# Weighing expert rows while they leave PSUM, adding them by accumulating gathers, and loading each block's tokens by a transposing DMA

## The chip, the cores and the metric

The kernel runs on one core of one Trainium2 chip. The metric is the device time of one execution in microseconds (us). Engines are named as in the profile: PE is TensorE, with its weight loads (PEld) on a line of their own, DVE is VectorE, ACT is ScalarE, POOL is GpSimd, SP is SyncE. A "q" behind an engine's name is its instruction queue issuing a DMA or waiting.

## The reference

One layer of masked graph attention and one layer with eight experts, over 4096 nodes of 256 numbers, in float32:

```python
q, k, v = xn @ Wq.T, xn @ Wk.T, xn @ Wv.T              # xn = layernorm(x)
scores = where(adj.T, q @ k.T, -1e30)
x = x + where(adj.T, softmax(scores, axis=1), 0) @ v

xn = layernorm(x)
weights, indices = top_k(xn @ gate_w.T, 2)             # 2 of 8 experts per node
weights = softmax(weights)
for e in range(8):
    y = (silu(xn @ w1[e].T) * (xn @ w3[e].T)) @ w2[e].T     # 256 -> 768 -> 256
    out = out + combine[:, e:e + 1] * y                # the weight, or 0
x = x + out
```

## The kernel before

Matrix products run on TensorE in float16, each operand split in a high and a low half, with three products (high*high, high*low, low*high) for each float32 one.

**Attention (`attention`).** 16 blocks of 256 queries, each in 8 steps of 512 keys. TensorE computes `scores` and, some ten steps behind, the product with the values; VectorE adds the mask, takes the maximum, subtracts it and makes the low half; ScalarE makes the mask (`make_mask`) and the exponentials. Spread over the steps `g` of later blocks, the finished block gets its second layernorm and its gate: `choose` (VectorE) takes the two best experts of each of its 256 nodes, `put_down` computes the row of `xs_d` that each (node, expert) pair gets, and `scatter` (GpSimd) writes the node's normalised row, high and low half in float16, to both places. `xs_d` in device memory has a region for each expert. When all is scattered, `pad` fills each region's last block with zeros, and a short chain of VectorE writes for each of `NB` = 39 blocks of 256 rows its expert (`eid`) and its first row (`row0`). For the combine, VectorE keeps both logits and ScalarE takes the exponential of their difference (`e_top`). A barrier ends the stage.

**Experts (`experts`).** All engines walk through the 39 blocks `b`, three to a turn of the loop (`passes`; the first and the last turn are written out). In a block the 768 hidden numbers come in six chunks `hc` of 128. For each chunk TensorE does `first` (12 matmuls for w1 and w3, into one of three `ps_ab` buffers), ScalarE `silu`, VectorE `hidden` (the product), ScalarE `high` and VectorE `low` (the halves), and two chunks later TensorE does `second` (6 matmuls, into `ps_y`). SP loads the block's 256 rows (`x_rows`, 256 KB, L1204); at `hc` = 3 of the block before TensorE transposes them by eight identity matmuls into `ps_t` (L1298), and ScalarE (`x_high`) and VectorE (`x_low`) copy them to `xs_t`. At `hc` = 2 of the next block ScalarE evicts `ps_y` (`y_out`, L1385) and writes it to `ys_d` (L1388). TensorE reads the next block's expert from `eid` into a register once a block. GpSimd meanwhile splits the weights of experts 0 to 7 into halves in SBUF; expert 0's w1 and w3 are split by ScalarE (L1372) and VectorE (L1441) at the stage's start.

**The combine.** Ahead of its first `hidden`, VectorE computes for each node the two rows of `ys_d` that hold its results, the smaller (`y_at[:, 0]`) and the larger, and the weights in that order (`which` to `mix`, L1477 to L1494). When the blocks of experts 0 to 6 are written (`limits[0]`), the SBUF of the first experts' weights is free: GpSimd gathers the low rows into `y_low` by 32 indirect DMAs of 128 rows (L1253); the nodes come in 8 parts of four such tiles. It weighs and adds the parts in `EARLY` itself (L1259, L1264), then waits for the blocks of all experts (`limits[1]`) and gathers the high rows (L1270). VectorE, behind its last block, does the rest of `EARLY` and `LATE`, and ScalarE weighs and GpSimd adds the parts in `SHARED` (L1276, L1282). SP loads the attention's result `x1_d` beside it and stores each finished part to `out` (L1214).

## Time and profile before

| | |
|---|---|
| median of 3 runs | 1357.47 us (1356.19 to 1359.05) |
| the profiled execution | 1355.62 us, span 1353.7 us |
| busy: PE, DVE, ACT, POOL | 1246.9, 957.1, 693.0, 400.8 us |
| attention stage | to about 815 us |
| 39 expert blocks | 829 to 1324 us |
| behind the last block | 1324 to 1353.7 us |
| DMA | 108.24 MB, mean 80 GB/s |

The span runs from the first to the last instruction of the profiled execution; its own time is 1.9 us longer. A line of a timeline has the start, the duration, the engine and line, the operation with its operands, and in brackets how long the engine stood before it and who ended that. Matmuls are pipelined, so a duration of 0.27 us stands beside starts that are 0.11 us apart: the step from start to start is what a matmul costs.

### The profile page before, as it was taken

Reading aid. Unit: us, or ns where it says so; the run is one execution under the profiler, and the core shown is the slowest. Engines: PE = TensorE matmul, PEld = TensorE weight load, DVE = VectorE, ACT = ScalarE, POOL = GpSimd, SP = SyncE. Lnnn points to the kernel's source line nnn. Section 1 sums busy time; section 2 is a strip of 40 time slices with the busy share of each in tenths; the row PEclk is TensorE's granted clock in tenths of the full one; section 3 lists DMA queues with packets and bytes.
Section 4 is the critical chain, followed back from the end, with each engine's and each line's share of the span. In section 5 each row is a group of like instructions: output and inputs, shape, how many; then the busy total and the mean of one; then the engine's idle time right before and its main releaser. Section 6 shows DMA issues by size and latency. Waiting matters only on the chain. (4 is left out here: it accounts for less than half of the span.)

```text
span 1353.7 us, 32852 instructions
## 1 busy us (share of the span) xinstructions
PE 1246.9 (92%) x11620; PEld 1093.6 (81%) x11621; DVE 957.1 (71%) x1785; ACT 693.0 (51%) x1090; POOL 400.8 (30%) x316
## 2 busy tenths in 40 slices
PE   2899999999999999999999854999999999999990
PEld 1788888888888888888888743888888888888880
DVE  5789999999999999999999965333333333333334
ACT  2746666666666666666666532343343444434342
POOL 3500001220122112211221355999920000002787
PEclk7999999999999999999999986999999999999996
DMA  9611002020031030200310315544411111112735
GB/s 321 208 31 34 17 9 87 32 82 21 25 94 32 9 87 32 83 20 25 94 33 9 102 59 167 156 136 161 132 40 45 46 39 39 46 39 92 233 91 190
DMA packets 99606, 108.24 MB, mean 80 GB/s; under 512 B 6144, under 2 KB 91392, under 8 KB 99520
## 3 DMA queue, kind: packets, MB, share of 16 engines
q1 hardware_dynamic: 77776, 60.84, 14.8%
q0 software_dynamic: 10048, 34.87, 8.0%
q10 hardware_dynamic: 11696, 11.27, 2.5%
q8 instruction: 67, 1.10, 0.3%
q14 instruction: 19, 0.16, 0.0%
HBM read 67.64 MB, written 39.32 MB: 79 GB/s over the span
## 5 line engine op out<-in xcount | busy, mean ns | idle before, releaser
L1454 DVE SCALAR_TENSOR_TENSOR ps_ab<-act_a,ps_ab 128x256 f32<-128x256 f32 x234 | 100.3, 429 | 296.4 <-ACT act_a L1392 296.2
L583 PE MATMUL ps_out<-val_hi,p_hi 128*128 128x257 f16 x1024 | 281.1, 275 | 5.0 <-DVE x_io L856 4.1
L556 PE MATMUL ps_scores<-qT_hi,kT_lo 128*128 128x256 f16 x1024 | 279.0, 273 | 0.0
L556 PE MATMUL ps_scores<-qT_lo,kT_hi 128*128 128x256 f16 x1024 | 279.0, 272 | 0.0
L583 PE MATMUL ps_out<-val_hi,p_lo 128*128 128x257 f16 x1024 | 279.0, 272 | 0.0
L556 PE MATMUL ps_scores<-qT_hi,kT_hi 128*128 128x256 f16 x1024 | 279.0, 272 | 0.0
L583 PE MATMUL ps_out<-val_lo,p_hi 128*128 128x256 f16 x1024 | 277.4, 271 | 0.0
L1310 PE MATMUL ps_ab<-xs_t_hi,w_hi 128*128 128x256 f16 x936 | 256.1, 274 | 2.6 <-DVE xs_t_lo L1448 2.6
L1310 PE MATMUL ps_ab<-xs_t_lo,w_hi 128*128 128x256 f16 x936 | 255.9, 273 | 0.0
L1310 PE MATMUL ps_ab<-xs_t_hi,w_lo 128*128 128x256 f16 x936 | 255.9, 273 | 0.0
L1392 ACT ACTIVATE act_a<-ps_ab 128x256 f32<-128x256 f32 x234 | 89.7, 383 | 290.9 <-PE ps_ab L1310 290.9
L743 ACT ACTIVATE e_sb<-t_sb,scales 128x1024 f32<-128x1024 f32 x128 | 147.1, 1149 | 167.7 <-DVE t_sb L987 167.7
L426 POOL TENSOR_SCALAR rstd<-mv 128x2 f32<-128x2 f32 x16 | 16.0, 997 | 599.6 <-DVE mv L869 599.6
L705 ACT ACTIVATE mask<-stage 128x1024 bf16<-128x1024 uint8 x128 | 135.0, 1055 | 78.5 <-DVE t_sb L1006 66.4
L1006 DVE TENSOR_TENSOR t_sb<-ps_scores,mask 128x1024 f32<-128x1024 f32 x128 | 155.3, 1213 | 4.7 <-PE ps_scores L556 3.7
L996 DVE TENSOR_TENSOR p_lo<-e_sb,p_hi 128x1024 f16<-128x1024 f32 x128 | 155.7, 1216 | 0.9 <-issue 0.6
L987 DVE TENSOR_TENSOR t_sb<-t_sb,m_row 128x1024 f32<-128x1024 f32 x128 | 155.4, 1214 | 0.3
L747 ACT ACTIVATE p_hi<-t_sb,scales 128x1024 f16<-128x1024 f32 x128 | 145.0, 1133 | 0.0
L1326 PE MATMUL ps_y<-w_hi,h_hi 128*128 x468 | 127.9, 273 | 7.1 <-ACT h_hi L1403 3.6
L1326 PE MATMUL ps_y<-w_hi,h_lo 128*128 x468 | 127.5, 273 | 0.0
L1326 PE MATMUL ps_y<-w_lo,h_hi 128*128 x468 | 127.5, 272 | 0.0
L958 DVE TENSOR_TENSOR run_max<-run_max,t_sb 128x1024 f32<-128x1024 f32 x96 | 117.1, 1220 | 2.2
(202 smaller groups left out, 2254.7 us busy)
## 6 DMA issues: line engine op xcount, KB each, us to landing
stage<-in_adj SPq DMA_DIRECT2D x64, 256.0 KB, 5.3
stage<-in_w_t POOLq DMA_DIRECT2D x21, 768.0 KB, 5.1
ys_d<-zero SPq DMA_DIRECT2D x6, 1664.0 KB, 14.5
x_rows<-xs_d SPq DMA_DIRECT2D x39, 256.0 KB, 2.7
ys_d<-y_sb ACTq DMA_DIRECT2D x39, 256.0 KB
t_sb<-in_x SPq DMA_DIRECT2D x8, 512.0 KB, 8.5
x_io<-in_x SPq DMA_DIRECT2D x16, 256.0 KB, 3.0
x_d<-x_io SPq DMA_DIRECT2D x16, 256.0 KB, 2.1
```

What stands on the lines that cost most here:

```text
L556: last = pe.matmul(ps_s[n % 2][:, s, :], kT[a][:, c, kt * P:(kt + 1) * P], q_t[w][:, r, c, :], start=(i == 0), stop=(i == len(terms) - 1))
L583: last = pe.matmul(ps_o[q][:, 0:width], (p_hi, p_lo)[a][:, slot, s * QB + q * P:s * QB + (q + 1) * P], val[w][:, kt, 0:width], start=(g == ...
L705: act.activation(mask[:, n % 2, :].rearrange("p (s q) -> p s q", s=KT), adj_sb[:, g, :, h * QB:(h + 1) * QB], ACT.Copy, scale=BIG, bias=-B ...
L743: act.activation(e_sb[:, (n - SUB_LAG) % 2, :], t_sb[:, slot, :], ACT.Exp, scale=col(EXP_SCALE)).then_inc(s_exp, 1)
L747: act.activation(p_hi[:, (n - SUB_LAG) % RING, :], t_sb[:, slot, :], ACT.Exp, scale=col(EXP_SCALE)).then_inc(s_phi, 1)
L958: dve.tensor_tensor(run_max[:, :], before, t_sb[:, n, :], ALU.max).then_inc(s_max, 1)
L987: dve.tensor_tensor(part, part, row, ALU.subtract).then_inc(s_sub, 1)
L996: dve.tensor_tensor(p_lo[:, (n - LO_LAG) % RING, :], e_sb[:, (n - LO_LAG) % 2, :], p_hi[:, (n - LO_LAG) % RING, :], ALU.subtract).then_inc ...
L1006: dve.tensor_tensor(t_sb[:, n, :], ps_s[n % 2][:, :, :].rearrange("p s q -> p (s q)"), mask[:, n % 2, :], ALU.add).then_inc(s_evac, 1)
L1310: last = pe.matmul(ps_ab[hc % BU][:, i, :], w_all[w][:, bass.ds(e, 1), i, at:at + P].rearrange("p e n -> p (e n)"), xs_t[a][:, n % BU, c, ...
L1326: last = pe.matmul(ps_y[q][:, 0:D], h_w[a][:, hc % BU, q * P:(q + 1) * P], w_all[w][:, bass.ds(e, 1), 2, hc * D:(hc + 1) * D].rearrange("p ...
L1454: dve.scalar_tensor_tensor(hid[hc % BU], act_a[:, hc % BU, :], H_SCALE, ps_ab[hc % BU][:, 1, :], ALU.mult, ALU.mult).then_inc(s_hid, 1)
```

## The change

- **Weights travel with the rows.** Each row of `xs_d` gets 32 more float16 places (1,088 B in place of 1,024): the exponentials of its eight logits less the largest, and of its sorted logits. ScalarE computes them in the attention stage (`gate_weights`, at `g` = 3) in place of the kept logits and of `e_top`. In the experts VectorE makes from them a column of weights per block (`row_weights`, at `hc` = 2), and `y_out` scales by it while it evicts `ps_y`, so the rows of `ys_d` are already weighted.
- **The combine** is then two additions. GpSimd loads each part of `x1_d` and gathers the low and then the high rows on top of it, with DMAs that add to their destination. It waits for just the blocks that a part needs (`need`, from running row counts kept for every part) and starts when expert 6's first block is written. VectorE's, ScalarE's and GpSimd's arithmetic at the end is gone. The index chain (`combine`) moves from ahead of block 0 into blocks 19 and 20.
- **Tokens** come by a transposing DMA on SP's queue straight into `xs_both` (whose halves are `xs_t`), a second small DMA loads the weights' part (`x_extra`). TensorE's transposes, `x_high`, `x_low` and `ps_t` are gone.
- TensorE's and VectorE's walk through the blocks is written out for all 39 in place of the loop.

```diff
-    xs_d = nc.dram_tensor("xs_d", (E * REGION, 2 * D), fp16, kind="Internal").ap()
+    xs_d = nc.dram_tensor("xs_d", (E * REGION, D + EXTRA // 2), u32, kind="Internal").ap()
...
+            def gate_weights(b, r):
+
+                act.wait_ge(s_pick, b * 5 + 2)
+                act.activation(less_max[:, :], top[:, :, 0:1].rearrange("p q k -> p (q k)"), ACT.Copy, scale=-1.0
+                               ).then_inc(s_less_max, 1)
+                act.wait_ge(s_less_max, b + 1)
+                for q in range(QT):
+                    extra = rows[:, r, q, ROW:FULL].bitcast(fp32)
+                    act.activation(extra[:, 0:E], logits[:, q, :], ACT.Exp, bias=less_max[:, q:q + 1])
+                    last = act.activation(extra[:, E:2 * E], top[:, q, :], ACT.Exp, bias=less_max[:, q:q + 1])
+                last.then_inc(s_ex, 1)
 
...
+                if g == 3 and alive(b - 3):
+                    gate_weights(b - 3, (n // GROUPS + 1) % 2)
...
+                    if not before_start(b - 1):
+                        dve.wait_ge(s_ex, b)
...
+                    if r == 1:
+                        dve.wait_ge(s_place, b + 1)
+                        dve.tensor_copy(kept["counts"][:, pair, :], next_row[0:1, None, :])
...
+                here = xs_d[bass.ds(at, TB), :]
+                extra = here[:, ROW // 2:].rearrange("(q p) r -> p q r", p=P)
+                tokens = here.bitcast(fp16)[:, 0:ROW]
+                sp.compute_val(extra.offset * 4)
                 if not (isinstance(it, int) and it == 0):
-                    sp.wait_ge(s_tps, b - BU + 1)
-                sp.dma_start(x_rows[:, n, :, :], src).then_inc(s_xr[n], 16)
+                    sp.wait_ge(s_ab, (b - BU + 1) * HC)
+                    sp.wait_ge(s_y_scale, b - BU + 1)
+                sp.dma_start_transpose(xs_both[:, n, :, :], tokens).then_inc(s_xr[n], 16)
+                sp.dma_start(x_extra[:, n, :, :].bitcast(u32), extra).then_inc(s_xe[n], 16)
...
+            for i in range(PARTS):
+                sp.wait_ge(s_high_in[i], 16 * PW)
...
+            pool.wait_ge(s_need, 1)
+
+            def blocks_written(i, k):
+
+                n = pool.value_load(need[0:1, i, k:k + 1], min_val=1, max_val=NB)
+                pool.compute_val(n * 16)
+                pool.wait_ge(s_rows, 1)
+                pool.wait_ge(s_ys, n * 16)
+
+            def own_rows(i):
+                if i == 0:
+                    blocks_written(i, 0)
+                pool.dma_start(x1_sb[:, tiles(i), :], x1_t[:, tiles(i), :]).then_inc(s_x1_in[i], 16)
+
+            def add_rows(i, k):
+                blocks_written(i, k)
+                if k == 0:
+                    pool.wait_ge(s_x1_in[i], 16)
+                else:
+                    pool.wait_ge(s_low_in[i], 16 * PW)
+                for t in range(i * PW, (i + 1) * PW):
+                    pool.indirect_dma_start(x1_sb[:, t, :], None, ys_d,
+                                            bass.IndirectOffsetOnAxis(ap=y_at[:, k, t:t + 1], axis=0),
+                                            compute_op=ALU.add).then_inc((s_low_in, s_high_in)[k][i], 16)
+
+            own_rows(0)
...
+                if i + 1 < PARTS:
+                    own_rows(i + 1)
+                add_rows(i, 0)
+            for i in range(PARTS):
+                add_rows(i, 1)
...
-            def transposes(n, b):
-
-                if not is_first(b):
-                    pe.wait_ge(s_txhi, b)
-                    pe.wait_ge(s_txlo, b)
-                for h in range(2):
-                    dst = ps_t[h][:, :].bitcast(fp16)
-                    for c in range(DC):
-                        for q in range(TBT):
-                            at = c * TB + q * P
-                            last = pe.transpose(dst[:, at:at + P],
-                                                x_rows[:, n % BU, q, h * D + c * P:h * D + (c + 1) * P], ident16[:, :])
-                last.then_inc(s_tps, 1)
...
-                pe.wait_ge(s_txhi, b + 1)
-                pe.wait_ge(s_txlo, b + 1)
+                pe.wait_ge(s_xr[n], it * 16 + 16)
...
-                    if hc == AHEAD and not is_last(b):
-                        pe.wait_ge(s_xr[(n + 1) % BU], (it + (n + 1) // BU) * 16 + 16)
-                        transposes(n + 1, b + 1)
                 if n == BU - 1 and not is_last(b):
-                    pe.reg_mov(carried[0], held[BU])
-                    pe.reg_mov(carried[1], held[BU - 1])
-
-            passes(pe, step)
+                    held[0], held[-1] = held[BU], held[BU - 1]
+
+            for it in range(PASSES):
+                for n in range(BU):
+                    step(n, it)
             for hc in range(HC - S2_LAG, HC):
                 second(NB - 1, hc, held[BU - 1])
...
-            def x_high(b, n):
-                act.wait_ge(s_tps, b + 1)
-                act.activation(xs_t[0][:, n % BU, :, :], ps_t[0][:, :].bitcast(fp16)[:, 0:DC * TB]
-                               .rearrange("p (c q) -> p c q", c=DC), ACT.Copy).then_inc(s_txhi, 1)
-
-            def y_out(b):
+            def y_out(b, n):
 
                 act.wait_ge(s_y_ps, b + 1)
+                act.wait_ge(s_y_scale, b + 1)
                 if not is_first(b):
                     act.wait_ge(s_ys, b * 16)
                 for q in range(TBT):
-                    last = act.activation(y_sb[:, q, :], ps_y[q][:, 0:D], ACT.Copy, scale=Y_INV)
+                    last = act.activation(y_sb[:, q, :], ps_y[q][:, 0:D], ACT.Copy, scale=y_scale[:, n % BU, q:q + 1])
                 last.then_inc(s_y, 1)
                 act.wait_ge(s_y, b + 1)
                 act.dma_start(ys_v[:, bass.ds(b * TBT, TBT), :], y_sb[:, :, :]).then_inc(s_ys, 16)
...
+            def row_weights(b, n, it):
+
+                dve.wait_ge(s_xe[n % BU], (it + n // BU) * 16 + 16)
+                if not (isinstance(it, int) and it == 0 and n < BU):
+                    dve.wait_ge(s_y, b - BU + 1)
+                e = dve.value_load(eid[0:1, bass.ds(b, 1)], min_val=0, max_val=E - 1)
+                extra = x_extra[:, n % BU, :, :]
+                dve.tensor_scalar(gate_sum[:, 0, :], extra[:, :, E + 1:E + 2].rearrange("p q k -> p (q k)"), 1.0, None,
+                                  ALU.add).then_inc(s_gate_sum, 1)
+                dve.wait_ge(s_gate_sum, b * 2 + 1)
+                dve.reciprocal(gate_sum[:, 1, :], gate_sum[:, 0, :]).then_inc(s_gate_sum, 1)
+                dve.wait_ge(s_gate_sum, b * 2 + 2)
+                dve.scalar_tensor_tensor(y_scale[:, n % BU, :],
+                                         extra[:, :, bass.ds(e, 1)].rearrange("p q k -> p (q k)"), Y_INV,
+                                         gate_sum[:, 1, :], ALU.mult, ALU.mult).then_inc(s_y_scale, 1)
+
...
+            def combine(i):
+
+                if i == 0:
+                    link(dve.tensor_tensor(which[:, :, :], flat_kt(chosen)[:, :, None].to_broadcast(per_choice),
+                                           expert_ids[:, None, :].to_broadcast(per_choice), ALU.is_equal))
+                if i == 1:
+                    link(dve.tensor_tensor(which[:, :, :], which[:, :, :], delta[:, None, :].to_broadcast(per_choice),
+                                           ALU.mult))
+                if i == 2:
+                    link(dve.tensor_reduce(flat_kt(y_row), which[:, :, :], axis=AX.X, op=ALU.add))
+                if i == 3:
+                    link(dve.tensor_tensor(flat_kt(y_row), flat_kt(y_row), flat_kt(place), ALU.add))
+                if i == 4:
+                    dve.tensor_tensor(y_at[:, 0, :], y_row[:, 0, :], y_row[:, 1, :], ALU.min)
+                    dve.tensor_tensor(y_at[:, 1, :], y_row[:, 0, :], y_row[:, 1, :], ALU.max).then_inc(s_rows, 1)
+
+
+                if i == 5:
+                    link(dve.tensor_tensor(need_f[:, :, :], kept["counts"][:, :, E - 2:E],
+                                           delta[0:1, None, E - 2:E].to_broadcast([1, PARTS, TOP]), ALU.add))
+                if i == 6:
+                    link(dve.tensor_scalar(need_f[:, :, :], need_f[:, :, :], 1.0 / TB,
+                                           (TB - 1.0) / TB - 0.5 + 0.5 / TB, ALU.mult, ALU.add))
+                    link(dve.tensor_scalar(need_f[:, :, :], need_f[:, :, :], ROUND, ROUND, ALU.add, ALU.subtract))
+                    dve.tensor_copy(need[:, :, :], need_f[:, :, :]).then_inc(s_need, 1)
...
-
-            passes(dve, step)
+                    if hc == AHEAD - 1:
+                        row_weights(b, n, it)
+                    if 0 <= b - NB // 2 < 2:
+                        combine((b - NB // 2) * HC + hc)
```

## Rows read from the trace of the kernel before

**Rows 1.** Windows: engine busy time in us (instructions), clock, DMA share, GB/s
```profile
60.00:720.00 660.00, 658.05 (x6151) 582.13 (x6152) 622.32 (x930) 406.98 (x409) 97.28 (x75) 1.00 0.15 43
...
1000.00:1200.00 200.00, 199.57 (x1861) 174.01 (x1859) 77.78 (x208) 81.65 (x241) 0.00 (x0) 1.00 0.13 42
```

**Rows 2.** Chain of waits between the stages: start us, us, what
```profile
823.88 4.70 DVE w_lo L1441 x2
...
829.14 2.93 DVE which L1477
...
836.05 0.20 DVE mix L1494
```

**Rows 3.** Timeline of PE, ramp: start us, us, engine, line, op, out<-in
```profile
825.76 1.04 PE L1298 MATMUL ps_t<-ident,x_rows 128*128 128x128 f16 x8 [18.63 <-DMA x_rows<-xs_d]
829.39 0.39 PE L1310 MATMUL ps_ab<-xs_t_hi,w_hi 128*128 128x256 f16 x1 [2.60 <-DVE xs_t_lo L1448]
...
832.77 0.33 PE L1310 MATMUL ps_ab<-xs_t_lo,w_hi 128*128 128x256 f16 x1
...
837.94 0.28 PE L1326 MATMUL ps_y<-w_hi,h_hi 128*128 x1 [2.76 <-ACT h_hi L1403]
```

**Rows 4.** Timeline of PE inside an expert block
```profile
1053.73 0.27 PE L1310 MATMUL ps_ab<-xs_t_hi,w_lo 128*128 128x256 f16 x1
1054.01 0.28 PE L1326 MATMUL ps_y<-w_hi,h_hi 128*128 x1
...
1054.70 0.61 PE L1298 MATMUL ps_t<-ident,x_rows 128*128 128x128 f16 x8
1055.15 0.27 PE L1310 MATMUL ps_ab<-xs_t_hi,w_hi 128*128 128x256 f16 x1
...
1058.97 0.27 PE L1326 MATMUL ps_y<-w_hi,h_lo 128*128 x1
1059.21 0.28 PE L1310 MATMUL ps_ab<-xs_t_hi,w_hi 128*128 128x256 f16 x1
```

**Rows 5.** Timeline of ScalarE: the writes of blocks 27 and 38
```profile
1189.04 0.38 ACTq L1388 DMA_DIRECT2D ys_d<-y_sb  x1
...
1324.17 0.38 ACTq L1388 DMA_DIRECT2D ys_d<-y_sb  x1
```

**Rows 6.** Timeline of POOL at the end
```profile
1241.61 0.80 POOL L1251 DMA_DIRECT2D w_lo<-x_d  x1 [251.28 <-DMA ys_d<-y_sb]
...
1337.52 0.95 POOL L1270 DMA_INDIRECT w_lo<-ys_d,y_at  x1 [0.30 <-issue]
...
1343.08 4.63 POOL L1282 TENSOR_TENSOR w_lo<-w_lo 128x1024 f32<-128x1024 f32 x2
```

**Rows 7.** Timeline of SP at the ramp
```profile
823.06 18.73 SPq L1204 DMA_DIRECT2D x_rows<-xs_d  x5
```

**Rows 8.** DMA issues: count, KB each, median us from issue to landing
```profile
x_rows<-xs_d SPq DMA_DIRECT2D x39, 256.0 KB, 2.7
...
out<-w_lo SPq DMA_DIRECT2D x8, 512.0 KB, 4.2
...
w_hi<-ys_d,y_at POOLq DMA_INDIRECT x48, 3.1
...
t_sb<-in_wv_t SPq DMA_DIRECT2D x1, 256.0 KB, 6.1
```

**Rows 9.** The pads' line: ns min/median/max, first and last start us
```profile
L322 SPq DMA_DIRECT2D xs_d<-zero x4: 372/376/385, 809.3 to 813.9; - x4
```

**Rows 10.** Timeline of VectorE and PE in block 38
```profile
1318.91 0.43 DVE L1454 SCALAR_TENSOR_TENSOR ps_ab<-act_a,ps_ab 128x256 f32<-128x256 f32 x1 [1.21 <-ACT act_a L1392]
...
1320.26 0.27 PE L1326 MATMUL ps_y<-w_hi,h_hi 128*128 x1
```

**Rows 11.** Chain of waits behind block 31
```profile
1238.90 2.15 DMA ys_d<-y_sb
```

**Rows 12.** Groups by line, from 760 us on: us, mean ns, idle before
```profile
L464 POOL DMA_INDIRECT xs_d<-rows,place_u x12 | 17.6, 1467 | 6.7 <-issue 6.4 <-ACT rows L722 0.3
```

More of the change, by code:

```diff
@@ L1144, in experts @@
         s_xr = [sem(f"b_xr{i}") for i in range(BU)]
-        s_tps = sem("b_tps")
-        s_txhi = sem("b_txhi")
-        s_txlo = sem("b_txlo")
+        s_xe = [sem(f"b_xe{i}") for i in range(BU)]
         s_ab = sem("b_ab")
@@ L1416, in step @@
                         high(b - 1, HC - 1)
-                    if hc == AHEAD + 1 and not is_last(b):
-                        x_high(b + 1, n + 1)
             passes(act, step)
             high(NB - 1, HC - 1)
-            y_out(NB - 1)
-            for i in SHARED:
-                act.wait_ge(s_low_in[i], 16 * PW)
-                for t in range(i * PW, (i + 1) * PW):
-                    last = act.activation(y_low[:, t, :], y_low[:, t, :], ACT.Copy, scale=mix[:, 0, t:t + 1])
-                last.then_inc(s_weighed_low, 1)
-            for i in SHARED:
-                act.wait_ge(s_high_in[i], 16 * PW)
-                for t in range(i * PW, (i + 1) * PW):
-                    high = y_high[t // cut][:, t % cut, :]
-                    last = act.activation(high, high, ACT.Copy, scale=mix[:, 1, t:t + 1])
-                last.then_inc(s_weighed_high, 1)
+            y_out(NB - 1, BU - 1)
             act.wait_ge(s_ys, 16 * NB)
```

189 lines of the change are left out of this document (42 added, 147 removed).

## The prediction

> **What bounds the kernel now.** I read the span by stage first. In the attention stage TensorE is busy 658 of 660 us, VectorE 622 and ScalarE 407; in the expert stage TensorE is busy 199.6 of 200 and the others under half [rows 1]. So there are four questions: does the change touch what covers the attention stage, what ends the ramp between the stages, what does an expert block cost on TensorE, and what runs after its last matmul?
>
> Ramp, by the chain of waits [rows 2]: behind the barrier ScalarE and VectorE split expert 0's first weights until 828.6; VectorE then copies the transposed tokens and runs the whole `which` to `mix` chain of the combine, 829.1 to 836.3, ahead of its first `hidden`. TensorE has filled all three `ps_ab` buffers by 834.9 and stands until 837.94 [rows 3].
>
> Block: matmuls follow each other at 0.109 us (35 steps from 1055.15 to 1058.97), 108 to a block. The eight transposes take 0.45 us (1054.70 to 1055.15); a register read ahead of `second` leaves 0.28 in place of 0.11; where the loop turns, once in three blocks, 0.24 stands for 0.11 [rows 4]. That makes 11.8 + 0.45 + 0.17 + 0.04 = 12.45 us a block.
>
> End: the last `ys_d` write goes out at 1324.2 [rows 5], but GpSimd ends last. It waits 251 us, until 1241.6, for block 31 to be written; up to 1338.5 it issues 64 gathers of 0.95 + 0.30 us, about 80 us, with weighing and sums between them, and its last sums end at 1347.7; then the last store goes out, and the span ends at 1353.7 [rows 6]. So in the last 112 us the end is set by GpSimd's issues (80) and arithmetic (22), not by TensorE.
>
> **The change, part by part.** Block counts come from routing the reference's inputs: the experts get 971, 1045, 995, 1116, 1003, 1031, 1045 and 986 rows, so blocks 0 to 35 hold rows, expert 6's end with block 31 (which the wait to 1241.6 shows too), and 36 to 38 are empty.
>
> *TensorE's transposes.* 38 groups lie between blocks: 38 x 0.453 = 17.2 us, all on the path, since TensorE has no idle there [rows 1]. The written-out loop saves 12 turns x 0.13 = 1.6. The copies `x_high` and `x_low` stood beside matmuls: nothing.
>
> *Ramp.* TensorE can start behind the split (828.6 + 0.25, its lag behind `x_low`, = 828.85), 0.54 earlier; the combine's chain moves into blocks 19 and 20. In the rows its matmuls are 0.21 us apart, the low clock of 1.2 GHz, from 829.39 until 832.77, and 0.109 after [rows 3]. If the low stretch is as long behind the new first matmul (3.4 us), the 36 matmuls end at 834.5, and `second(0)`, whose operands are ready by about 833, starts there: gain 3.4. If it counts from the first work of any kind, the transposes at 825.76 (7.0 us), they end at 836.2: gain 1.8. I take 3.4: the stretch fits the unbroken run better.
>
> *Transposing DMA.* The trace has none. It is issued up to two blocks (24 us) ahead on SP, whose queue holds only these and the new `x_extra` loads. The first has from 823.06, where SP issues the load now [rows 7], to 828.85: 5.8 us. Bounds: the same 256 KB by a plain load, 2.7 us; the slowest load of 256 KB (`in_wv_t`, under the kernel's start) 6.1 [rows 8]. I take no cost; the upper bound costs 0.3. Each us above 5.8 costs one at the start; from 12.0 us apiece it is the bound. The Trainium skill, DMA: Bandwidth & Descriptors, Latency and other measured facts, puts a transposing DMA at 261 GB/s; by it the data need an estimated 1.0 us and the sum would stay as it is. That speed is in no row here.
>
> *VectorE's `row_weights`*, once a block behind `low(b, 1)`: a register read and three small operations with waits. The small ones are 0.2 us each by the combine's [rows 2]. The read lies between the 0.17 that TensorE's shows [rows 4] and 1.16 us (the pads go out every 1.53 us, issue 0.376, with one read each) [rows 9]. So 0.8 to 1.8 us, taken as 1.3. Behind it wait `hidden(b, 3)` and `low(b, 2)`: VectorE ends `low` at 1317.70, begins `hidden` at 1318.91 after 1.21 idle, and the `second` that needs that `low` starts at 1320.26; less 0.85 for the two operations, 1.71 us are free, and 1.9 with TensorE's own register read at this place [rows 10]. It hides; with the cover gone each 0.1 us would cost 3.9. The combine's steps in blocks 19 and 20 go one per `hc`: at most 1.2 once, if `which` again takes 2.9 [rows 2]. ScalarE's scale by a column instead of a constant lies in its idle half [rows 1].
>
> *Attention stage.* Removed: one small VectorE copy per block. Added: five small ScalarE operations per block (0.2 each by the combine's, 1.0 us of the 41 that a block lasts) on an engine with 253 us idle of 660 [rows 1], behind a `max` of VectorE's previous step; VectorE's new wait on `s_ex` is for the block before. Rows of 1,088 B in place of 1,024 make scatters and pads 6% longer: up to 0.2 us behind the last pads. Nothing in all.
>
> *End.* No weighing and no sums: `x1_sb` gets its rows by 64 accumulating gathers, part by part: low rows need 28, 28, 29, 29, 30, 30, 31, 32 blocks written, high rows 33, 33, 34, 34, 35, 35, 36, 36. Block 27 goes out at 1189.04 - 3.4 - 28 x 0.453 - 1.2 = 1171.8 and lands 2.15 later [rows 5, 11], 1173.9; block 35 follows eight new periods of 11.95 behind, 1269.5. From 1173.9 GpSimd has 64 gathers, 8 loads of 1.1 and 17 register reads (0.5 each, between 0.2 and 1.2): 17 + 64c, with c the time of one gather. At c = 1.25 it keeps pace with the blocks; the last eight run from 1269.5 to 1279.5, land 3.1 later [rows 8], and the last store ends the kernel 6.0 us behind (as 1347.7 to 1353.7 [rows 6]): 1288.6. TensorE's path: last write out at 1324.2 - 3.4 - 17.2 - 1.6 = 1302.0, landed at 1304.1, end 1.8 later (6.0 less the store's landing of 4.2 [rows 8]): 1306.0.
>
> So the tail is hidden while 1173.9 + 17 + 64c + 9.1 stays under 1306.0: c under 1.66 us. The trace has no accumulating gather. Below: 1.25, a plain one [rows 6]; an accumulate has nothing to skip. Above: 1.47 + 0.30 = 1.77, the mean of the last twelve scatters [rows 12]. The DMA engines don't bind: 42 GB/s at a share of 0.13 [rows 1] is 323 GB/s for all, so a gather's 128 KB take 0.41 us of 1.25, and 0.8 with the destination read as well. I take 1.25 to 1.5, nearer the plain gather, which is the same instruction in the same stage.
>
> Sum against the profiled execution (1355.62, span 1353.7): span 1306.0, 47.7 less (22.2 by TensorE's last block, 25.5 of tail): **1307.9 us**. The median is 1357.47, 1.9 above that execution and inside the scatter of the three.
>
> **Rivals.** (1) Accumulating gathers hold GpSimd 1.66 to 2.40 us each; the span ends at 1200.0 + 64c: at 2.0 1328.0, so 1329.9 us. For it: a third address per row. Against: the DMA engines have room. (2) The other side: the same mechanism above 2.40 us, where it eats the whole gain; at 2.5 1360.0, so 1361.9 us, slower. No row of an indirect DMA's mean reaches it. (3) The transposing DMA is slow: at 15 us apiece 39 x (15 - 12.0) = 117 more, 1425; slower from 13.2 us. Against: 12 us is over four plain loads. (4) `row_weights` overruns its cover by 0.3 us: +12, 1320. (5) The change does not do what it says, `need` or `y_at` coming late: they are computed by block 20, seven blocks before their use; no chance worth a number.
>
> **How the numbers follow.** Forecast 0.62; rival 1 0.16; rival 2 0.08; rival 3 0.07; rival 4 0.07. A measurement tells about 0.2% (2.7 us) from no change. Faster: 0.62 + 0.16 + 0.07, less 0.01 for rival 1's last few us: 0.84; same 0.02; slower 0.14. The forecast's own range is 1303 to 1314 (low: shorter gaps at the register reads, which the traffic of the gathers now widens; high: the 1.6 of the ramp, up to 2 us of first transposing DMA, a first `which` of 2.9, the pads). The 8 in 10 range takes in rival 4 and rival 1 up to c = 2.15: 1303 to 1340.
>
> **What would show it.** Right: a block period of 11.95 us; `second(0)` near 834.5; the last `ys_d` write out near 1302 and the end within 5 us of it, GpSimd's last gather before it; no wait of TensorE for the transposing DMA. Wrong: gathers over 1.66 us apart; TensorE waiting for `xs_both` in each block; VectorE late with `hidden` at `hc` = 3 and a gap on TensorE behind it; an attention stage in which TensorE's busy share falls.

## The result, and the profile after

The changed kernel takes 1343.59 us (median of 4, 1340.17 to 1343.77) against 1356.83 (1355.84 to 1359.05) for the kernel before on the same chip: a ratio of 0.9896 [0.9878, 0.9914]. It is faster, as forecast, but by 13 us where 50 were forecast, and 1343.6 lies above the range (1303 to 1340). The profiled execution took 1343.77 us, its span 1342.0, against 1306.0 in the sum.

First the windows of the kernel after (columns as in [rows 1]).

```profile
60.00:720.00 660.00, 658.03 (x6147) 581.77 (x6148) 622.14 (x923) 418.26 (x468) 97.30 (x75) 1.00 0.15 44
840.00:1000.00 160.00, 139.64 (x1185) 117.47 (x1186) 77.96 (x163) 53.62 (x154) 141.41 (x81) 0.96 0.47 134
1000.00:1200.00 200.00, 197.35 (x1780) 171.95 (x1779) 84.25 (x260) 78.62 (x230) 0.00 (x0) 1.00 0.19 45
1200.00:1300.00 100.00, 97.62 (x883) 85.27 (x882) 40.80 (x123) 38.98 (x114) 75.81 (x53) 1.00 0.80 145
```

The attention stage is as it was: 658.03 us of TensorE in 660. The loss stands in the second row: between 840 and 1000 TensorE is busy 139.64 us of 160 and its clock is 0.96; in the kernel before it is busy 157.68 us there, at a clock of 1.00. In this stretch GpSimd is at work (141 us); from 1000 to 1200 it does nothing, and TensorE has 197.35 of 200, still 2.2 less than in [rows 1].

The writes of `ys_d` give the length of a block. These are ScalarE's issues of the first one, the eleventh and the last (the last answers to the last of [rows 5]).

```profile
849.52 0.39 ACTq L1355 DMA_DIRECT2D ys_d<-y_sb  x1
...
998.36 0.38 ACTq L1355 DMA_DIRECT2D ys_d<-y_sb  x1
...
1336.74 0.38 ACTq L1355 DMA_DIRECT2D ys_d<-y_sb  x1
```

The first ten periods are 14.88 us each on average, those behind them 12.08, where I had forecast 11.95 for all. Below, the late period of a kernel is its mean from the first write behind 1000 us to the last one: 12.08 here. The ledger of the span against the sum of the prediction:

| | forecast | measured | off by |
|---|---|---|---|
| first write of `ys_d` (849.97 before, less 3.4 and 0.45) | 846.1 | 849.52 | 3.4 |
| from there to the last write | 455.9 | 487.2 | 31.3 |
| from there to the end of the span | 4.0 | 5.3 | 1.3 |
| span | 1306.0 | 1342.0 | 36.0 |

Now the chain of waits inside the second block of the kernel after (start us, us, what).

```profile
849.96 0.39 ACT act_a L1359
850.35 0.02 issue
850.37 0.43 DVE ps_ab L1401
850.80 0.33 DVEq L1414
851.13 0.67 issue
851.80 0.19 DVEq L1414
...
852.10 3.11 DVE gate_sum L1416
...
855.72 0.35 DVE ps_ab L1401
856.07 0.02 issue
856.09 0.39 ACT h_hi L1370
856.48 0.14 issue
856.63 1.33 PE ps_y L1305 x6
```

L1416 is the first operation of `row_weights`, an add on 128x2 numbers, and it takes 3.11 us. Here and below such an operation is called held, and the time that it stands the hold. Behind it wait `hidden`, `high` (its tile is `h_hi`) and `second`, as the prediction had listed. The timeline of all engines at this place shows with what it coincides.

```profile
852.08 3.09 POOL L1231 TENSOR_TENSOR w_lo<-stage,w_hi 128x1536 f16<-128x1536 f32 x1
852.10 3.10 DVE L1416 TENSOR_SCALAR gate_sum<-x_extra 128x2 f32<-128x2 f32 x1 [0.97 <-issue]
...
855.23 0.17 DVE L1419 RECIPROCAL gate_sum<-gate_sum 128x2 f32<-128x2 f32 x1
```

GpSimd's `w_lo` of the weight split runs from 852.08 to 855.17, VectorE's add from 852.10 to 855.20. Over all blocks (L1416 and L1421, ns min/median/max) the add is short where GpSimd is idle, and so is the scale:

```profile
L1416 DVE TENSOR_SCALAR gate_sum<-x_extra x39: 168/169/3103, 839.4 to 1328.8; 128x2 f32<-128x2 f32 x39
...
L1421 DVE SCALAR_TENSOR_TENSOR y_scale<-x_extra,gate_sum x39: 160/160/2829, 839.9 to 1329.3; 128x2 f32<-128x2 f32 x39
```

TensorE stands 2.10 us before its next matmul, at 856.63. Behind some of these stalls it also runs slowly for a while. The first row here is the stretch behind that stall, the second the one behind a stall of 2.02 us at 885.94 (columns as above):

```profile
856.60:860.30 3.70, 3.67 (x19) 2.69 (x20) 0.45 (x2) 0.00 (x0) 3.53 (x3) 0.54 0.65 213
885.90:889.60 3.70, 3.66 (x34) 3.31 (x35) 1.21 (x4) 0.66 (x2) 3.53 (x3) 1.00 0.75 214
```

At a clock of 0.54, the level of 1.2 GHz for nearly all of the 3.7 us, it does 19 matmuls where it does 34 at 1.00. Four stretches between 850 and 1000 us look like the first row. At 15 matmuls of 0.109 us each they cost an estimated 6 us; with the hold gone (`gate_sum_in_psum`, below) the clock of 840 to 1000 is 1.00.

The reciprocal between the add and the scale is never held (165 to 167 ns). By the Trainium skill, SBUF — State Buffer, SBUF: two separate sides, VectorE and GpSimd share a port pair that one instruction locks for its whole length, and VectorE asks for it with two inputs in SBUF or in a mode that uses two ports. The trace agrees: held for up to 3.10 us beside one instruction of 3.09.

At the end GpSimd, which had waited until 28 blocks were written (compare [rows 6]), issues gathers without waiting for a block again.

```profile
1207.42 1.55 POOL L1257 DMA_DIRECT2D w_lo<-x_d  x2 [214.75 <-DMA ys_d<-y_sb]
...
1334.84 1.55 POOL L1266 DMA_INDIRECT w_lo<-ys_d,y_at  x1 [0.30 <-issue]
```

An accumulating gather takes 1.55 + 0.30 = 1.85 us of GpSimd, not 1.25 to 1.5. When the last one has landed, SyncE issues the last store:

```profile
1338.68 0.37 SPq L1215 DMA_DIRECT2D out<-w_lo  x1
```

The span ends 7.2 us behind the start of the last gather. The distance is 7.1 to 7.4 us in every kernel below whose 64 gathers all accumulate, but for `loop_of_tensor_engine` (7.8). In the four kernels with plain gathers for half or all of them it ends 2.5 to 2.6 us behind the last write of `ys_d`. By this the writes alone would have ended the kernel after at 1339.3; the gathers end it at 1342.0. The forecast had it the other way round.

The transposing DMA, which had worried me more, is issued in 1.25 us and lands in 3.1 to 5.8:

```profile
L1209 SPq DMA_TRANSPOSE xs_both<-xs_d x39: 1237/1248/2157, 825.3 to 1297.3; - x39
...
DMA to landing us min/median/max: 3.1/3.2/5.8
```

### The profile page after: what moved, and what is told of

It reads as the page before. It is cut to its first block and busy times, and to the rows that moved or that the text cites. A ratio compares the mean times of both kernels' runs of the same rounds, so it can differ in the third digit from the quotient of the medians.

```text
span 1342.0 us, 31964 instructions
## 1 busy us (share of the span) xinstructions
PE 1239.9 (92%) x11308; PEld 1081.2 (81%) x11308; DVE 966.3 (72%) x1810; ACT 690.8 (51%) x1114; POOL 421.1 (31%) x302
## 5 line engine op out<-in xcount | busy, mean ns | idle before, releaser
L1289 PE MATMUL ps_ab<-xs_both,w_hi 128*128 128x256 f16 x1872 | 326.1, 276 | 22.6 <-DVEq L1396 22.6
L1289 PE MATMUL ps_ab<-xs_both,w_lo 128*128 128x256 f16 x936 | 258.4, 276 | 0.0
L1289 PEld LDWEIGHTS ps_ab<-xs_both,w_hi 128*128 x1872 | 185.5, 99 | 46.3 <-issue 22.6
```

The costliest lines, as they stand in the source:

```text
L1289: last = pe.matmul(ps_ab[hc % BU][:, i, :], w_all[w][:, bass.ds(e, 1), i, at:at + P].rearrange("p e n -> p (e n)"), xs_t[a][:, n % BU, c, ...
```

## The experiments

Times are medians beside runs of the kernel before (1357.2 to 1357.8 in the several groups). The first, `base_sp_flat`, is the kernel after with SyncE's walk over the blocks written out; the others of the kernel after have this too.

> The changed kernel with one thing different: SP's walk through the 39 blocks is written out in place of the loop. It is the base of the other runs. SP only loads, two blocks ahead, so every theory expects the changed kernel's time again: 1340 to 1344 us, with the blocks between 850 and 998 us still 14.8 us apart on average and the later ones 12.1.

Measured: 1343.2 us, ratio 0.9893 [0.9876, 0.9909]. It stands for the kernel after.

**The held operation.** The edit of `gate_sum_in_psum`:

```diff
-        gate_sum = sb("gate_sum", [P, 2, TBT], fp32)
+        gate_sum = pb("gate_sum", [P, 2, TBT])
```

> As the base, but the small tile gate_sum lies in PSUM, so neither the addition nor the last product of row_weights has both sides, or two operands, in SBUF. Theory L (VectorE's small addition of SBUF to SBUF, and its product of two SBUF tiles, stand until GpSimd's running instruction ends, and only that makes the early blocks slow): gate_sum drops from up to 3.1 us to 0.2 in every block, the blocks before 1000 us go from 14.8 to about 12.3 apart, the end comes 25 to 28 us earlier, near 1315. Rival Q (the register read and the chain of waits in row_weights are too long beside the weight traffic): nothing changes, 1340 to 1344. Rival G (GpSimd's gathers are the bound at the end): the blocks get faster but the end stays near 1340.

Measured: 1317.87 us (1317.32 to 1318.69), 0.9709 [0.9693, 0.9725]: 25.3 us for one small tile that lies in PSUM, the memory that TensorE writes to, in place of SBUF, the engines' common working memory. VectorE's groups from 835 to 1000 us (busy us, mean ns | idle before):

```profile
L1418 DVE TENSOR_SCALAR gate_sum<-x_extra 128x2 f32<-128x2 f32 x14 | 2.3, 164 | 6.7 <-issue 6.7
L1423 DVE SCALAR_TENSOR_TENSOR y_scale<-x_extra,gate_sum 128x2 f32<-128x2 f32 x14 | 2.2, 156 | 2.0 <-DVE gate_sum L1421 0.2
```

In the kernel after the add had a mean of 1860 ns here. The first ten periods fall from 14.87 to 12.28 us. PSUM could be more than a way around GpSimd, so `weight_split_in_halves` leaves `gate_sum` in SBUF and shortens what holds it:

```diff
-                pool.tensor_tensor(w_all[1][:, e, k, :], w, w_all[0][:, e, k, :], ALU.subtract).then_inc(s_split, 1)
+                for j in halves:
+                    pool.tensor_tensor(w_all[1][:, e, k, j], w[:, j], w_all[0][:, e, k, j], ALU.subtract
+                                       ).then_inc(s_split, 1)
```

(and the two `tensor_scalar` ahead of it alike)

> The kernel after the change (gate_sum in SBUF as it is) with each of GpSimd's three operations of the weight split cut into two of half the columns (1.55 us in place of 3.09 for the longest). Theory L (VectorE's SBUF-to-SBUF add waits until GpSimd's running instruction ends): gate_sum takes at most 1.6 us in place of 3.1, which lies within the 1.7 us of cover that I had worked out, and most of the 25 us comes back: 1318 to 1328 us. Rival H (VectorE gets in only when GpSimd stops issuing, or with back-to-back halves waits for both): gate_sum still up to 3.1 us and the time at 1343.

Measured: 1324.57 us (1324.31 to 1325.28), 0.9758 [0.9745, 0.9772]. The add takes at most 1.3 us in place of 3.1, and 18.6 of the 25.3 us come back. VectorE waits for the one running instruction, not for a pause of GpSimd.

```profile
L1423 DVE TENSOR_SCALAR gate_sum<-x_extra x39: 168/169/1315, 839.7 to 1309.2; 128x2 f32<-128x2 f32 x39
```

**The gathers.** `gathers_without_add` leaves the sums out of the result.

```diff
-                                            bass.IndirectOffsetOnAxis(ap=y_at[:, k, t:t + 1], axis=0),
-                                            compute_op=ALU.add).then_inc((s_low_in, s_high_in)[k][i], 16)
+                                            bass.IndirectOffsetOnAxis(ap=y_at[:, k, t:t + 1], axis=0)
+                                            ).then_inc((s_low_in, s_high_in)[k][i], 16)
```

> As the base, but the 64 gathers overwrite their destination in place of adding to it (the sums are left out). The accumulate was sized at 1.25 to 1.5 us of GpSimd and shows 1.85. If the add is what makes it dear, a gather takes 0.95 + 0.30 = 1.25 us here. Theory L: TensorE's path ends last anyway, so the end moves by 0 to 2 us only. Rival G (the gathers are the bound): the end comes earlier by up to 64 x 0.6 = 38 us, less what the blocks' own times hold back, some 5 us or more.

Measured: 1340.07 us (1338.72 to 1340.14), 0.9869 [0.9852, 0.9885], 3.1 less. GpSimd's line from 1000 us on:

```profile
L1268 POOL DMA_INDIRECT w_lo<-ys_d,y_at x64 | 61.1, 955 | 43.2 <-issue 35.3 <-DMA w_lo<-x_d 4.1 <-DMA ys_d<-y_sb 3.8
```

So the add costs 0.6 us a gather, 38 us of GpSimd in all, of which 3 show at the end. The same on top of `gate_sum_in_psum`, `psum_and_plain_gathers`:

> The kernel of gate_sum_in_psum with gathers that overwrite instead of accumulate (the sums are left out of the result), 1.25 us each on GpSimd in place of 1.85. GpSimd's last gather now starts at 1308.9, TensorE's last write at 1310.8. By my prediction's rule (the tail is hidden below 1.66 us, here the blocks are later than predicted, so the threshold is higher) the gathers lie beside TensorE's path and the time falls by the landing alone, 0 to 1 us: 1317 to 1318. Rival G (the gathers still set the end): as much as 4 us less.

Measured: 1314.93 us (1312.27 to 1316.75), 0.9679 [0.9663, 0.9695]: 2.9 less again, more than by the landing alone. The gathers were not hidden as I had it. With them accumulating, the span ends 7.2 us behind the last one (1308.93 to 1316.1); with plain ones it ends 2.5 us behind the last write (1312.47 to 1315.0). So the accumulating gathers are the path that ends last, by 2 to 3 us in both pairs.

**The transposing DMA alone.** The kernel before with the load that transposes in place of `x_rows`, the transposes and their copies; the combine is as before.

```diff
-                sp.dma_start(x_rows[:, n, :, :], src).then_inc(s_xr[n], 16)
+                sp.dma_start_transpose(xs_both[:, n, :, :], src).then_inc(s_xr[n], 16)
```

> The kernel before with one part of the change: tokens come by the transposing DMA (SP written out), TensorE's transposes and their two copies are gone; rows of 1,024 bytes, combine and weights as before. Prediction: 38 x 0.453 = 17.2 us less between the blocks, and at the end the last block's GpSimd chain (issues and sums) moves with block 31, so the whole end comes 14 to 17 us earlier, near 1341. Rival D (the transposing DMA costs TensorE something, by its traffic or by a first load that comes late): the period of a block stays above 12.2 us, 1345 or more.

Measured: 1343.19 us (1342.64 to 1344.66), 0.9898 [0.9882, 0.9915]. This half by itself gives the 14 us that the whole change gave. Its blocks take 12.00 us between 1000 and 1200 (late period 11.92), TensorE is busy 199.72 us of 200, and the last write goes out at 1306.20; GpSimd's old tail then ends the kernel at 1340.9. The transposes were worth what [rows 4] said.

**The longer block.** With the hold gone the late period is still 12.08 us, against 11.92 in `transposing_dma_alone`. `no_row_weights` takes away VectorE's `row_weights`, the `x_extra` load and the scale by a column (the weights are left out of the result).

```diff
-                sp.dma_start(x_extra[:, n, :, :].bitcast(u32), extra).then_inc(s_xe[n], 16)
...
-                act.wait_ge(s_y_scale, b + 1)
...
-                    last = act.activation(y_sb[:, q, :], ps_y[q][:, 0:D], ACT.Copy, scale=y_scale[:, n % BU, q:q + 1])
+                    last = act.activation(y_sb[:, q, :], ps_y[q][:, 0:D], ACT.Copy, scale=Y_INV)
...
-                    if hc == AHEAD - 1:
-                        row_weights(b, n, it)
```

> The kernel of gate_sum_in_psum without row_weights on VectorE, without the x_extra load on SyncE, and with a constant scale in y_out (the rows' weights are left out of the result). Theory R (VectorE's register read of the same table of experts lies beside TensorE's and makes the latter's gap 0.33 in place of 0.18): gaps at TensorE's register read back to 0.17 to 0.19, block period 12.00 in place of 12.13, so 38 x 0.13 = 5 us less at the last ys_d write, about 1313 us. Rival P (the period grew because TensorE's loop is written out, or because of the accumulating gathers): the period stays at 12.13 and the time within 1 us of 1317.9. If in the blocks beside GpSimd's weight split the period (12.26 there) also falls to 12.0, the rest of row_weights was held there as well; if not, VectorE's other work is.

Measured: 1311.34 us (1311.05 to 1312.54), 0.9663 [0.9648, 0.9677], late period 11.87. 6.5 us hang on one of these things. My own guess, two register reads at once, was tried by `row_weights_later`:

```diff
-                    if hc == AHEAD - 1:
+                    if hc == AHEAD + 1:
                         row_weights(b, n, it)
```

> The kernel of gate_sum_in_psum with row_weights two chunks later on VectorE (behind low(b, 3) at hc = 4 in place of low(b, 1) at hc = 2), so that its register read no longer lies beside TensorE's read ahead of second(b, 1). Theory R (two engines that read a register from the tables at once delay each other): TensorE's gap at its read, 0.27 to 0.33 above the usual step, falls to the 0.10 to 0.14 of no_row_weights, the late block period from 12.08 to 11.87 to 11.92, and the time by up to 38 x 0.17 = 6.5 us, to 1311 to 1313. Rival V (VectorE's few operations themselves cost TensorE the time, through hidden and low that come late): a gap of 0.1 to 0.2 us appears two chunks later and the time stays near 1317.9.

Measured: 1317.99 us, 0.9711 [0.9698, 0.9724]; the gap is still 0.23 to 0.45, and none appears two chunks later. Both theories fell. Three more kernels each took one thing.

> gate_sum_in_psum with row_weights taking the column of expert 0 for every block, in place of a register read of the block's expert (the weights of the other experts' rows are wrong). If VectorE's register read costs the time, wherever it stands: TensorE's gap 0.10 to 0.14, period 11.87, about 1311 us. If VectorE's three small operations or something else does: 12.08 and 1317.9.

(`e = 0` in place of `e = dve.value_load(...)`.) Measured: 1317.0 us (1315.92 to 1318.21), 0.9702 [0.9685, 0.9718], period 12.07: not the read.

> no_row_weights (1311.34 us) with the x_extra load put back on SyncE, read by nobody (the weights are left out of the result). If the load (16 KB in pieces of 64 B, and its issue of 0.5 us behind the transposing DMA) costs the time: period 12.08 and 1317.9 us. If not: 11.87 and 1311.3 us.

(The load put back into `no_row_weights`.) Measured: 1310.5 us, 0.9657 [0.9641, 0.9673], period 11.88: not the load.

> gate_sum_in_psum with row_weights as it is, but y_out scales by a constant (the weights are computed and left out of the result). If ScalarE's scale by a column of y_scale costs the time: late block period 11.87, about 1311 us. If not: 12.08 and 1317.9.

(`scale=Y_INV` in place of `scale=y_scale[...]`, nothing else.) Measured: 1311.8 us (1311.1 to 1313.57), 0.9670 [0.9654, 0.9686], period 11.90. That is it: the edit of ScalarE that I had costed at nothing. Here the same place in a block, of `gate_sum_in_psum` first

```profile
1117.06 0.84 ACT L1354 ACTIVATE y_sb<-ps_y,y_scale 128x256 f32<-128x256 f32 x2
1118.07 0.38 ACTq L1357 DMA_DIRECT2D ys_d<-y_sb  x1
...
1118.56 0.38 ACT L1361 ACTIVATE act_a<-ps_ab 128x256 f32<-128x256 f32 x1 [0.66 <-PE ps_ab L1291]
...
1119.31 0.42 DVE L1408 TENSOR_TENSOR h_lo<-ps_ab,h_hi 128x256 f16<-128x256 f32 x1
...
1120.33 0.28 PE L1307 MATMUL ps_y<-w_hi,h_hi 128*128 x1
```

and in `constant_scale`:

```profile
1111.38 0.66 ACT L1354 ACTIVATE y_sb<-ps_y 128x256 f32<-128x256 f32 x2
1112.20 0.38 ACTq L1357 DMA_DIRECT2D ys_d<-y_sb  x1
1112.69 0.39 ACT L1361 ACTIVATE act_a<-ps_ab 128x256 f32<-128x256 f32 x1 [0.66 <-PE ps_ab L1291]
...
1113.45 0.42 DVE L1408 TENSOR_TENSOR h_lo<-ps_ab,h_hi 128x256 f16<-128x256 f32 x1
...
1114.46 0.28 PE L1307 MATMUL ps_y<-w_hi,h_hi 128*128 x1
```

`y_out`'s pair takes 0.84 us with a column scale and 0.66 with a constant. Behind it stand the issue of the write, `silu(b, 2)`, `hidden(b, 2)` and `low(b, 1)`, and `second(b, 1)` starts 0.60 us behind the end of `low(b, 1)` in one and 0.59 in the other. From the start of `y_out` to that matmul it is 3.27 and 3.08 us; the 0.18 of the longer pair arrives whole on TensorE. The chain is not the whole of it: in the second block of the kernel after (above) TensorE started 0.15 us behind what it had waited for, here it starts 0.6 behind `low`. What fills the rest, where its register read stands, is not shown. So "ScalarE idle half the time" [rows 1] was no cover here.

If this chain makes the gap, shortening it elsewhere closes it. `ys_store_later` moves the issue of the write:

```diff
                 last.then_inc(s_y, 1)
+
+            def y_store(b):
                 act.wait_ge(s_y, b + 1)
                 act.dma_start(ys_v[:, bass.ds(b * TBT, TBT), :], y_sb[:, :, :]).then_inc(s_ys, 16)
...
+                    if hc == S2_LAG and not is_first(b):
+                        y_store(b - 1)
```

> gate_sum_in_psum with ScalarE's issue of the ys_d write (0.38 us and its wait) moved from ahead of silu(b, 2) to behind high(b, 1). Theory C (the chain sets the gap): silu(b, 2) starts about 0.35 us earlier, low(b, 1) too, TensorE's gap of 0.27 to 0.33 falls to near nothing, the late period from 12.08 to about 11.80 (108 steps of 0.109), 38 x 0.28 = 10 us less at the last write; the gathers then set the end (GpSimd's last one started at 1308.9), so about 1312 to 1314 us. Rival (the register read itself costs the gap): at least 0.17 stays, period 11.95 or more if the scale's part alone goes, or 12.08.

Measured: 1314.08 us (1313.18 to 1315.39), 0.9682 [0.9668, 0.9695]; late period 11.92, last write at 1303.30 (1310.79 without the edit), GpSimd's last gather at 1304.29. `silu` starts 0.35 us earlier as expected, and in some blocks (those at 1103 and 1115 us) the gap is gone; in others 0.06 to 0.43 stays, with `low` done 0.65 to 1.02 us ahead. The chain is one part of the gap and something at the register read another. Only 3.8 us of the 7.5 at the last write reach the end, as the gathers end last here too.

> The kernel before the change with the same edit alone. Theory C: its gap of 0.17 to 0.20 at the same place closes, block period 12.45 to about 12.27, last ys_d write 6 to 7 us earlier; but GpSimd's tail (1353.7 behind 251 us of waiting, 112 us of issues and arithmetic) sets the end and starts only with block 31's landing, 5.5 us earlier: about 1351 to 1353 us. Rival (the register read): no change, 1357.5.

Measured: 1361.65 us (1358.68 to 1363.84), 1.0031 [1.0019, 1.0043]. Neither expectation: the kernel before gets slower, its late period grows from 12.40 to 12.50 and its gap from 0.17 to 0.21 to between 0.20 and 0.47. Why is open.

**TensorE's loop.** `loop_of_tensor_engine` walks in a hardware loop again, as before the change.

```diff
-            for it in range(PASSES):
-                for n in range(BU):
-                    step(n, it)
...
+            passes(pe, step)
```

(and two registers that carry the experts from turn to turn)

> The kernel of gate_sum_in_psum with TensorE's walk as a loop again (first and last pass written out, the others in a hardware loop with two carried registers), as before the change. My prediction gave the written-out form 1.6 us (12 turns of 0.13): by it 1319.5. Rival P (the written-out form costs 0.13 us in every block): 1313. No difference at all, 1317.9, would say that neither the turns nor the written-out code shows.

Measured: 1321.65 us (1320.31 to 1321.98), 0.9733 [0.9718, 0.9747]. The written-out form is worth 3.8 us at the end and 5.2 between the first and the last write, not 1.6: the late period is 12.22 against 12.08, and the blocks where the loop does not turn are longer too.

**The ramp.** The chain of waits of the kernel after there:

```profile
831.04 6.67 PE ps_ab L1289 x36
...
837.79 0.82 PE ps_y L1305 x6
```

36 matmuls in 6.67 us; the first 25 or so are 0.21 us apart, the clock of 1.2 GHz, the others 0.109. Against the forecast the first matmul is 2.2 us late (831.04 for 828.85) and `second(0)` 3.3 (837.79 for 834.5). `warm_transposes_of_identity`:

```diff
             held = {0: expert(0), -1: None}
+            for i in range(90):
+                pe.matmul(ps_y[1][:, 0:P], ident16[:, :], ident16[:, :], start=True, stop=True)
```

> The kernel of gate_sum_in_psum with 90 matmuls of the identity (128x128 each, into ps_y, overwritten later) on TensorE ahead of its first wait of the expert stage, where it now stands from about 822 to 831. Theory W (the 36 first matmuls run at 0.21 us apart because TensorE stood idle before them): the first chunk runs at 0.11 apart, 3 to 4 us come off the ramp and, since TensorE's last block still sets the end, off the span: about 1314 us against 1317.9. Rival (the low clock is counted from the stage's first heavy work, or the drain of the attention stage sets it): the first chunk stays at 0.21 and the time stays at 1317.9. If the 90 matmuls themselves end later than 831, the first real matmul starts that much later.

Measured: 1315.81 us (1315.03 to 1317.95), 0.9694 [0.9678, 0.9709], 2.1 less.

```profile
825.70 6.98 PE L1319 MATMUL ps_y<-ident 128*128 128x128 f16 x90 [17.07 <-PEq L102]
832.52 0.38 PE L1291 MATMUL ps_ab<-xs_both,w_hi 128*128 128x256 f16 x2
832.74 0.27 PE L1291 MATMUL ps_ab<-xs_both,w_lo 128*128 128x256 f16 x1
```

The real matmuls now run 0.109 us apart from the first on; the 90 ended 1.4 us too late, which takes back part. The last write is 4.4 us earlier than in `gate_sum_in_psum`, the end just 2.1, as the gathers set it. With 66 of them (in `all_together`) `second(0)` starts 4.3 us behind the first matmul in place of 6.75.

The 2.2 us of the later start come ahead of the barrier. In the last matmuls of the attention stage the kernel after has this stretch:

```profile
773.78 0.28 PE L585 MATMUL ps_out<-val_hi,p_hi 128*128 128x257 f16 x1 [2.82 <-DVE x_io L869]
...
775.10 0.42 PE L585 MATMUL ps_out<-val_hi,p_lo 128*128 128x257 f16 x1
775.32 0.42 PE L585 MATMUL ps_out<-val_hi,p_hi 128*128 128x257 f16 x1
...
778.31 0.27 PE L585 MATMUL ps_out<-val_hi,p_lo 128*128 128x257 f16 x1
```

About 16 steps of 0.21 us stand where the kernel before, behind the same wait of 2.82, has 0.109: 1.7 us. Every profile with ScalarE's `gate_weights` has it, and none of those with the attention stage of before. I took it for their doing, and `no_weights_at_all` left them out:

```diff
+            pool.memset(rows[:, :, :, ROW:FULL], 0.0).then_inc(s_ex, 1)
...
-                if g == 3 and alive(b - 3):
-                    gate_weights(b - 3, (n // GROUPS + 1) % 2)
```

> The kernel of no_row_weights (1311.34 us) that also leaves out the five small ScalarE operations per block in the attention stage, and the waits on them (the rows still carry 64 B more, set to zero once). In all profiles with those operations TensorE runs 15 or 16 matmuls at 0.21 us apart at 775 to 779, behind the last waits of the attention stage, and in neither of the two without them; the expert stage starts 2.3 us later. Theory G (the operations shift the drain so that the clock falls there): no slow stretch, w_lo of expert 0 starts at 824.5 or before in place of 826.2, the time falls by about 1.5 to 2 us. Rival B (the longer rows do it): the start stays at 826.2.

Measured: 1311.63 us, 0.9662 [0.9649, 0.9675], as `no_row_weights`. The slow stretch is still there (13 steps), and `w_lo` starts at 826.17. So it is not ScalarE's work; the longer rows or the other edits of that stage were not tried apart.

**Together.** `all_together` has `gate_sum` in PSUM, 66 matmuls of the identity, the later `row_weights`, and for the low rows plain gathers with `x1` added behind them:

```diff
             def own_rows(i):
-                if i == 0:
-                    blocks_written(i, 0)
-                pool.dma_start(x1_sb[:, tiles(i), :], x1_t[:, tiles(i), :]).then_inc(s_x1_in[i], 16)
+                pool.wait_ge(s_low_in[i], 16 * PW)
+                pool.dma_start(x1_sb[:, tiles(i), :], x1_t[:, tiles(i), :], accum_op=ALU.add).then_inc(s_x1_in[i], 16)
```

> gate_sum in PSUM, 66 matmuls of the identity ahead of the first chunk (in place of 90, which ended 1.4 us too late), row_weights two chunks later, and fewer accumulating gathers: the low rows come by plain gathers (1.25 us each on GpSimd), x1 is added by a plain accumulating load behind them, and only the high rows come by accumulating gathers. TensorE's path: the first chunk 3.7 us shorter than in gate_sum_in_psum and up to 6 us from the register reads, so its last write at 1301 to 1304; GpSimd's 32 x 0.6 = 19 us less lets it wait for the blocks again. If both hold, the end is 5.3 us behind the last write: 1308 to 1311 us. If the gathers still set the end: above 1313.

Measured: 1312.72 us (1311.06 to 1313.92), 0.9670 [0.9657, 0.9684], 1.7 above the upper end of what I expected: the register-read theory on which part of it stood is wrong, and the late period is 12.14. GpSimd now ended 6 us ahead of the last write. With the later issue of the writes as well:

> all_together (1312.72 us) with the same edit: by theory C the period of 12.14 falls to about 11.82, 12 us less at the last write; GpSimd ended 7.6 us ahead of it there and may now share the end: 1301 to 1305 us. Rival: 1312.7.

Measured: **1307.44 us** (1306.47 to 1310.6), 0.9638 [0.9623, 0.9652] against the kernel before, some 36 us under the kernel after. The late period is 11.94, not the 11.82 of theory C.

## Why the prediction missed

The 36.0 us of the ledger split at the write of block 27, for which the gathers wait: out at 1204.72 where I had 1171.8, 32.9 late, and 137.3 us from there to the end of the span where I had 134.2. The first part is the hold and the column scale: that write goes out at 1178.82 in `gate_sum_in_psum` and at 1172.06 in `constant_scale`, where I had it: up to there the blocks without the two make up for the late ramp. The second part is the gathers. Over all 38 periods the hold costs 26.2 us and the column scale 7.3, while the blocks without both take 453.9 us for my 455.9. At the end of the kernel they are worth 25.3 and 6.1. Step by step, largest first:

*`row_weights`: failed.* This is the step that put the time outside the range. "The small ones are 0.2 us each by the combine's [rows 2]" took the price from operations beside which GpSimd only issued loads or waited, and put it where GpSimd splits weights. The cover of 1.7 to 1.9 us was about right: when the hold fell to 1.3 us, most of the loss went. Rival 4 named the place but asked for 0.3 us of overrun in every block; it was 2.6 us on average (14.88 less 12.28) in the ten or so beside the weight split, a part of it through TensorE's clock. The evidence was in the trace of before: `which` of [rows 2] took 3 us, and the next operation of the same shape 0.69. I noted it as the price of a first `which`. GpSimd's `w_lo` ran beside it:

```profile
827.05 4.47 POOL L1230 TENSOR_TENSOR w_lo<-stage,w_hi 128x1536 f16<-128x1536 f32 x1
...
829.06 3.01 DVE L1477 TENSOR_TENSOR which<-chosen,expert_ids 128x512 f32<-128x512 f32 x1
...
832.10 0.69 DVE L1479 TENSOR_TENSOR which<-which,delta 128x512 f32<-128x512 f32 x1
```

It ended at 831.52 and `which` 0.55 us behind it. In the kernel after, where the same operation stands in block 19 with GpSimd idle, it takes 0.68 us; the 2.9 were no price of `which`:

```profile
L1440 DVE TENSOR_TENSOR which<-chosen,expert_ids x1: 680/680/680, 1092.8 to 1092.8; 128x512 f32<-128x512 f32 x1
```

The old block code had no VectorE operation from SBUF to SBUF: `hidden` and `low` both have an operand in PSUM. The change brought in the first.

*ScalarE's column scale: failed.* "Lies in its idle half": it lies between two matmul groups on a chain, 0.18 us in a late block, 6.1 at the end.

*Transposes and transposing DMA: held.* 14.0 us for this half alone, with the tail of before as the bound, and blocks of 12.00 us; the 39 transfers are hidden. Rival 3 is out.

*Written-out loop: right sign, mis-sized*, 5.2 us between the writes for 1.6, and 3.8 at the end.

*Ramp: failed.* Of the 3.4 us, 2.2 are the later start, half a us of it before the last waits of the attention stage and the rest the slow stretch. "Nothing in all" for that stage was wrong by this. The other 1.1 are the low clock, 5.2 us long behind the first matmul and not 3.4.

*Gathers: failed.* c is 1.85 us, above my limit of 1.66, so they are not hidden: they end the kernel, as rival 1 had it. My other terms around them were too dear (10.6 us in `gate_sum_in_psum`, from 1181.52 to 1310.5 less 64 gathers, for my 17), and the writes' own end is 2.6 us behind the last one, not 4.0. Rival 1 gives 1318.4 for the span by its formula; from my own write of block 27, 1171.8, the measured 137.3 us would give 1309.1, so with the blocks on time this step would have cost 3.1 us and stayed inside the range. In the kernel after, the gathers start so late, behind the held blocks, that their end is late by all of the 32.9 us.

*Combine's chain, `need`, `y_at`: held;* none of them waits on the path.

## What to carry to other kernels

Before an operation goes onto an engine, look at what the engine beside it does at that moment, not at what the operation took elsewhere: where VectorE and GpSimd both work in SBUF, a 0.17 us operation can cost as much as GpSimd's longest instruction, and one operand in PSUM took it out here. A stall of the bound engine can cost clock as well. An engine's idle half is no cover for an operation that stands between two steps of the bound engine; follow the chain behind it. Where two chains end close together, take the end's distance from the last step of each over several kernels: the one with the constant distance set it. An unexplained first-of-its-kind duration in the profile is worth one look at the neighbours' rows.

## What the runs showed of the hardware that I had not expected

- A VectorE add on 128x2 numbers from SBUF to SBUF took 3.10 us beside a GpSimd instruction of 3.09, at most 1.3 with GpSimd's instructions halved, and 0.16 with its output in PSUM.
- TensorE ran at a clock of 0.54 for the 3.7 us behind one stall of 2.1 us, and at 1.00 behind another of 2.0.
- An accumulating indirect gather held GpSimd 1.55 us, the plain one 0.95 (each with 0.30 behind it), and landed 3.7 to 6.7 us after issue.
- ScalarE's copy from PSUM of 128x256 with a column scale: 0.84 us a pair, with a constant 0.66.
- A transposing DMA of 256 KB took SyncE 1.25 us to issue and landed in 3.2.
- The same edit, a later issue of the writes, made one kernel 3.8 us faster (1317.87 to 1314.08) and the kernel before 4 us slower. The cause stays open, as does that of the slow stretch at 775 us.
